# The first tile of x in two column halves, added to banks opened by matmuls of zeros

**Trace summary.** The page is one execution under the profiler, slowest core; times in us unless marked ns, Lnnn a source line. Parts: engine busy times, 40 slices in busy tenths (PEclk is TensorE's granted clock), DMA queues, the critical chain, the costliest instruction groups (busy, mean ns, idle before and its releaser), DMA issues.

```text
span 277.4 us, 3244 instructions
## 1 busy us (share of the span) xinstructions
PE 273.4 (99%) x1205; PEld 223.9 (81%) x1205; DVE 211.9 (76%) x214; ACT 161.5 (58%) x180; POOL 16.0 (6%) x22
## 2 busy tenths in 40 slices
PE   8999999999999999999999999999999999999995
PEld 3888888888888888888888888888888888888885
DVE  3865378999977686994960699989979999789253
ACT  2556532554454447757975997596496553789100
POOL 0000000000000000000123314600000000000000
PEclk9999999999999999999999999999999999999999
DMA  6999989724244898679799999999500000000034
GB/s 195 375 368 374 363 298 285 245 76 150 81 151 152 249 288 284 209 192 364 206 247 255 211 211 184 192 203 206 216 1 0 2 0 0 2 0 0 0 141 164
DMA packets 35535, 49.50 MB, mean 178 GB/s; under 512 B 2368, under 2 KB 25152, under 8 KB 35520
## 3 DMA queue, kind: packets, MB, share of 16 engines
q1 hardware_dynamic: 32496, 39.34, 43.2%
q0 software_dynamic: 2592, 9.44, 17.8%
q10 hardware_dynamic: 432, 0.52, 0.7%
HBM read 37.75 MB, written 2.10 MB: 144 GB/s over the span
## 4 chain that ended last, share of the span: by engine, by line
PE 99%; DVE 0%; issue 0%
PE psum L430 90%; PE psum L569 8%; PE psum L440 1%; DVE lin L1140 0%; DVE zeros L1011 0%
## 5 line engine op out<-in xcount | busy, mean ns | idle before, releaser
L430 PE MATMUL psum<-mov_hi,sta_hi 128*128 128x512 f32 x222 | 85.0, 389 | 0.0
L430 PE MATMUL psum<-mov_hi,sta_lo 128*128 128x512 f32 x222 | 84.9, 389 | 0.0
L430 PE MATMUL psum<-mov_lo,sta_hi 128*128 128x512 f32 x222 | 84.9, 389 | 0.0
L430 PEld LDWEIGHTS psum<-mov_hi,sta_hi 128*128 128x128 f32 x222 | 41.6, 188 | 9.4 <-issue 0.7
L430 PEld LDWEIGHTS psum<-mov_lo,sta_hi 128*128 128x128 f32 x222 | 41.6, 188 | 8.8
L430 PEld LDWEIGHTS psum<-mov_hi,sta_lo 128*128 128x128 f32 x222 | 41.6, 188 | 8.6 <-DVE sta_lo L1024 0.2
L430 PE MATMUL psum<-qm_hi,qs_hi 128*128 128x512 f32 x112 | 43.6, 389 | 0.0
L430 PE MATMUL psum<-qm_lo,qs_hi 128*128 128x512 f32 x112 | 43.6, 389 | 0.0
L430 PE MATMUL psum<-qm_hi,qs_lo 128*128 128x512 f32 x112 | 43.6, 389 | 0.0
L635 ACT CAST sta_hi<-w_raw 128x1024 fp32r<-128x1024 f32 x18 | 19.0, 1055 | 30.9 <-PE psum L430 22.9
L907 DVE TENSOR_TENSOR sta_lo<-w_raw,sta_hi 128x1024 fp32r<-128x1024 f32 x18 | 22.0, 1224 | 16.1 <-ACT sta_hi L635 16.1
(11 more groups left out here) (96 smaller groups left out, 346.2 us busy)
## 6 DMA issues: line engine op xcount, KB each, us to landing
x<-xT SPq DMA_DIRECT2D x22, 512.0 KB, 7.4
w_raw<-emb SPq DMA_DIRECT2D x34, 256.0 KB, 4.3
w_raw<-linT SPq DMA_DIRECT2D x34, 256.0 KB, 5.2
f<-emb SPq DMA_DIRECT2D x8, 512.0 KB, 7.8
x<-x POOLq DMA_DIRECT2D x8, 512.0 KB, 9.0
sig<-x POOLq DMA_DIRECT2D x4, 512.0 KB, 9.2
x<-sig POOLq DMA_DIRECT2D x4, 512.0 KB, 7.1
outT<-lin SPq DMA_DIRECT2D x7, 256.0 KB, 2.1
```

The source lines that it names most:

```text
L430: return nc.tensor.matmul(psum[:, bank, :], sta[:, st, d * P:(d + 1) * P], mov[:, mt, :], start=start, stop=stop, skip_group_check=skip)
```

**Timings so far.**

| | before |
|---|---|
| median of three runs (lowest, highest) | 279.33 us (279.15, 280.28) |
| the profiled execution's own time | 279.17 us |
| its span in the profile | 277.4 us |
| TensorE matmuls, busy | 273.4 us, 99% |
| TensorE weight loads, busy | 223.9 us, 81% |
| VectorE, busy | 211.9 us, 76% |
| ScalarE, busy | 161.5 us, 58% |

**Reference program.**

```python
sum_emb = x @ emb                                   # x 1024x2048, emb 2048x512
sum_sq = x * x @ (emb * emb)
interaction = 0.5 * (sum_emb * sum_emb - sum_sq)
h = relu(interaction @ mlp1_w.T + mlp1_b)           # 512x512
return x @ linear_w.T + linear_b + h @ mlp2_w.T + mlp2_b
```

**Change tried.** The transfer of x's first tile becomes two, by column halves, both on the sync queue and ahead of the first linT piece. The matmuls of zeros go from seven to five: three as before, and one for each of banks 4 and 5, with the start flag and no stop. The two unsplit matmuls of 512 columns become four of 256, which add to those banks; the first pair waits for the first half of x, the second for the second. VectorE's cast of the tile waits for both halves.

```diff
-    WARM_UPS = 7
+    WARM_UPS = 5
-        x0_loaded = [sem(f"x0_loaded{t}") for t in range(2)]
+        x0_loaded = [sem(f"x0_loaded{c}") for c in range(3)]
-            sp.dma_start(x[:, A12 * 8, :], xT[8, :, 0:NB]).then_inc(x0_loaded[0], 16)
+            sp.dma_start(x[:, A12 * 8, 0:NH], xT[8, :, 0:NH]).then_inc(x0_loaded[0], 16)
+            sp.dma_start(x[:, A12 * 8, NH:], xT[8, :, NH:NB]).then_inc(x0_loaded[1], 16)
             sp.dma_start(w_raw[0][:, 0, NH:], linT[8, :, 0:NH]).then_inc(l0_loaded, 16)
...
-            for _ in range(WARM_UPS):
+            for _ in range(WARM_UPS - 2):
                 nc.tensor.matmul(psum[:, BANKS - 1, :], zeros[:, 0:P], zeros[:], start=True, stop=True)
+            for d in range(2):
+                nc.tensor.matmul(psum[:, BANK_SET[PB] * DT + d, :], zeros[:, 0:P], zeros[:], start=True, stop=False)
...
-            pe.wait_ge(x0_loaded[0], 16)
             pe.wait_ge(e0_loaded, 16)
-            for d in range(2):
-                mm = product(SET + d, w_raw[0], 0, d, x, A12 * 8, start=True)
+            for c in range(2):
+                pe.wait_ge(x0_loaded[c], 16)
+                for d in range(2):
+                    mm = nc.tensor.matmul(psum[:, SET + d, c * NH:(c + 1) * NH], w_raw[0][:, 0, d * P:(d + 1) * P],
+                                          x[:, A12 * 8, c * NH:(c + 1) * NH], start=False, stop=False)
...
             def first_x_hi(t):
-                dve.wait_ge(x0_loaded[t], 16)
+                if t == 0:
+                    dve.wait_ge(x0_loaded[0], 16)
+                dve.wait_ge(x0_loaded[t + 1], 16)
```

More of the change, by code:

```diff
@@ L766, in _ @@
             eng.dma_start(w_raw[0][:, 0, 0:NH], emb[8, :, 0:NH]).then_inc(e0_loaded, 16)
-            eng.dma_start(x[:, A12 * 8 + 1, :], xT[9, :, 0:NB]).then_inc(x0_loaded[1], 16)
+            eng.dma_start(x[:, A12 * 8 + 1, :], xT[9, :, 0:NB]).then_inc(x0_loaded[2], 16)
             eng.dma_start(w_raw[0][:, 1, NH:], linT[9, :, 0:NH]).then_inc(l1_loaded, 16)
```

**Forecast.** TensorE was taken to bound the kernel, its split products' start set by linT's landing. Gain of 0 to 0.1 us against loss of 0 to 0.4 us gave likeliest +0.15 us, 279.5 us, between 278.8 and 280.6.

**Outcome.** Run time stayed within half a per cent, up by 0.19%.

The changed kernel takes 280.17 us (median of 20 runs, 279.53 to 280.41), the kernel before 279.62 us (20 runs, 279.05 to 280.40). The ratio is 1.0019, 95% interval 1.0011 to 1.0026: slower by about 0.5 us. The profiled execution took 279.90 us with a span of 278.1 us, against 279.17 and 277.4 us before.

The account below looks back on a forecast made before the run.

Parts of the forecast that it names:

- a shift of the start is a shift of the end: From 4.31 us, one unbroken run of matmuls takes 248.28 us, so its start moves the end if loads keep up.
- linT's landing as the binder: At 6.1 us, before the first split product: its weight load waits for a cast that waited for the linT transfer.
- linT's delay: On the sync queue: the extra issue pushes linT back about 0.42 us, partly hidden by shared transfer time; loss 0 to 0.4 us.
- The early start: At the kernel's head: fewer zeros and half of x let the unsplit products start 0.1 to 0.3 us earlier at best.
- emb's landing: Ahead of the unsplit products: emb's piece lands only at about 4.13 us (0.73 + 3.4), limiting their earlier start.
- this gain would be swallowed: Before the split products: a wait swallows the unsplit products' earlier start, leaving 0 to 0.1 us gain at the end.
- The way to slower that was named: After five zeros: an idle gap leaves unsplit products at half rate, doubling some 1.7 us, to 281.0 us; slower had chance 0.13.

**Why the prediction was right, and where its sum was off.**

**The main cause.** The change makes the kernel 0.19% slower because the second half of x now stands ahead of linT on the sync queue, so that linT, the weights of the first split product, lands late. Its transfer now stands third on the sync queue, is issued at 1.65 us for 1.18, and its cast starts at 6.31 us for 5.58. With linT put third in the old kernel, behind emb's second piece, and nothing else changed, the kernel took 1.0022 times as long (1.0011 to 1.0032). With the second half of x moved to ScalarE's queue, so that linT was second again and everything else of the change stayed, it took 0.9999 times as long (0.9988 to 1.0010). So the place of that transfer is what costs the time, and a late linT is enough to cost as much.

**That a shift of the start is a shift of the end,** the prediction's first step, held wherever the split products ran at the full rate from their first load and were not held up after it. Taken against the execution before (first split product's weight load at 6.10 us, 279.17 us in all):

| kernel | that load | later by | whole time later by |
|---|---|---|---|
| changed | 6.83 us | 0.73 us | 0.73 us |
| linT third, alone | 7.18 us | 1.08 us | 1.07 us |
| second half of x on the other queue | 6.58 us | 0.48 us | 0.55 us |
| five zeros, alone | 6.97 us | 0.87 us | 1.49 us |

The last row is the exception: there the first split product itself still ran at the lower rate.

**The forecast was no change within 0.5%, a little slower, with linT's landing as the binder: this was right, but not in its sum.** The mis-sized term is linT's delay. It was put at one issue, 0.42 us, partly hidden behind shared transfer time, with +0.15 us and at most +0.4 us in all; no run shows such hiding. In the profiled execution the issue came 0.47 us later, and the transfer took 0.2 us more from issue to landing (4.6 for 4.4 us), hiding nothing; 0.73 us showed in full. Over all runs the loss is about 0.5 us (0.0019 x 279.62), above the sum's own upper end; the 280.17 us lay in the stated range only because that range, up to 280.6 us, left more room than the sum.

**The early start was put at 0.1 to 0.3 us; it was 0.55 us** (3.73 for 4.28 us). The bound was emb's landing as measured before, and that moved too: emb's transfer took 3.0 us for 3.4 from issue to landing (3.0 to 3.2 us in the five kernels with x's tile in halves, 3.4 us in the three without). The prediction held a landing fixed that the change itself could move. That this gain would be swallowed ahead of the split products was right for the start itself.

**The way to slower that was named, unsplit products at half rate, is real.** It was priced at 281.0 us; with five zeros as the only edit the kernel took 281.09 us, ratio 1.0050 (1.0033 to 1.0066). That the price was met so closely is luck: its six runs lay at 280.6 to 280.7 us and at 281.5 to 281.8 us. Nor does it need fewer zeros: with seven zeros and linT third in the old kernel the loads took 324 ns as well. In the changed kernel the unsplit products did run at half rate (weight loads of 324 ns for 189), but the rest of the change pays it back: with linT on time, five zeros and halves of x together come out at 0.9999. Two parts of that are in the trace with the second half of x on ScalarE's queue: the products start at 3.83 us for 4.28, and the full rate comes by 6.4 us, where with five zeros alone it came between 7.0 and 7.7 us.

**What one profile of each kernel does not show.** The runs before spread from 279.05 to 280.40 us, those of the changed kernel from 279.53 to 280.41 us: the change takes away the shortest times and leaves the longest where they were. The profiled executions are each the fourth fastest of twenty. In both, 273.07 us follow the first split product's load, so the medians of 279.62 and 280.17 us put that load at about 6.55 and 7.1 us (an estimate), 0.45 and 0.3 us later than in the profiles. So linT's landing held the start in the execution before that was profiled, but probably not in the median one: with linT issued second, no trace has its cast start later than 5.87 us, which puts the load at about 6.4 us (5.87 + 0.41 + 0.11). The unsplit products at the lower rate can hold it as well, before and after the change, but no such execution of either kernel was profiled.

**What stays open.** How much of the loss is linT's and how much is that of the lower rate. Some of the 0.0020 between the changed kernel and that with linT on time may come from an earlier rise of the rate, not from linT: in the changed kernel's profiled execution linT's cast and the last weight load of the unsplit products were both done at 6.72 us. Seven zeros within the change gave 1.0009 (1.0001 to 1.0018), too near to its 1.0019 (1.0011 to 1.0026) to say what the two zeros are worth there. Also open is why the rate rises when it does. TensorE's idling ahead of the unsplit products does not sort the traces: after 0.22 us in the changed kernel the loads were still slow until about 6.45 us, after 0.32 us with the second half of x on the other queue they were fast by 6.4 us, after 0.78 us with five zeros alone between 7.0 and 7.7 us; with no idling they were fast from 4.25 us before the change, but with linT third in the old kernel still slow at 6.11 us.

**What to carry to other kernels.**

When the compute at the head of a kernel waits for several small transfers, ask which of them the first uninterrupted run of work waits for last, and count how many issues stand ahead of it on its queue: here one more issue ahead of it on its own queue put it off by 0.73 us. If a load is split, try its second part on another queue, which brought the time back to that of before here, and look at what then comes third. Price an early start together with the rate at which TensorE will run it, since an earlier start with less work ahead may be paid for by half rate. And before a wait is read off one profile, see where that execution lies among the kernel's runs: both profiles here came from the faster ones.

**What was not expected of the hardware.**

The column of the granted clock does not show the lower rate. In stretches of the changed kernel (length us, PE busy, granted clock, DMA share, GB/s):

```profile
3.73:4.28 0.55, 0.55 (x1) 1.00 0.65 170
4.28:5.21 0.93, 0.93 (x4) 1.00 0.85 220
```

The weight loads of its zeros:

```profile
1.59 0.15 PEld L441 LDWEIGHTS psum<-zeros 128*128 128x128 bf16 x1 [0.28 <-issue]
2.02 0.15 PEld L444 LDWEIGHTS psum<-zeros 128*128 128x128 bf16 x1 [0.27 <-issue]
```

The granted clock reads 1.00, while weight loads take 0.34 us and zeros of 512 columns come 0.43 us apart (2.02 - 1.59), which is the level of 1.2 GHz (512 / 0.43 = 1,190 columns per us); later products of 512 columns come 0.227 us apart, near the level of 2.4 GHz (2,260 columns per us). The Trainium skill, page "TensorE: Matmul & The Clock Gate", section "Wait — 56ns, not 53.3ns?", gives 426.7 ns between matmuls of 512 columns at the lower level; this trace agrees with its 0.43 us.

Seven zeros did not make the rate sure: with seven zeros the old kernel's profiled execution had loads of 189 ns for the unsplit products, and the changed kernel with seven zeros 313 ns. The Trainium skill, page "TensorE: Matmul & The Clock Gate", section "What's actually happening", says that the number of matmuls at the lower rate varies between runs of one kernel; no kernel was profiled here more than once to show that.

The place on the queue weighed more than the bytes ahead. On the sync queue, the transfer issued third at about 1.65 us landed at 6.1 to 6.8 us in five kernels, be it linT or half of x. linT issued second, at 1.18 us, was there for a cast at 5.50 to 5.87 us in four kernels, with 256 KB of x ahead of it (5.58 us before the change, 5.87 us with five zeros alone) or 128 KB. The rows with 128 KB ahead and the second half of x third on the sync queue, with five and with seven zeros:

```profile
5.50 0.40 ACT L776 CAST sta_hi<-w_raw 128x256 fp32r<-128x256 f32 x1 [2.07 <-DMA w_raw<-linT]
5.86 0.40 ACT L776 CAST sta_hi<-w_raw 128x256 fp32r<-128x256 f32 x1 [2.43 <-DMA w_raw<-linT]
```

Only with the second half of x on ScalarE's queue, ahead of x's second tile, did the cast come at 4.58 us, with the same 128 KB ahead of linT and the same issue at 1.18 us. So what the other queue carries counts too. The Trainium skill, page "DMA: Bandwidth & Descriptors", section "Queues, rings and completion order", says that each DMA engine takes turns between the queues that it has work for; that fits, but no run here tests it.
